# Output projection of 14 heads for three token tiles placed inside the last pair of attention heads, with other loads and fewer weight casts

### What does this kernel compute?

```python
# attention: 16 heads of 128, causal
q = (x @ Wq).reshape(b, s, H, Dh); k = (x @ Wk).reshape(b, s, H, Dh); v = (x @ Wv).reshape(b, s, H, Dh)
scores = where(mask, -inf, einsum('bqhd,bkhd->bhqk', q, k))
ctx = einsum('bhqk,bkhd->bqhd', softmax(scores / sqrt(Dh)), v).reshape(b, s, H * Dh)
x = layernorm(x + ctx @ Wo)
# feed-forward on flat = x.reshape(-1, 2048): 2 shared experts, 16 routed (top 4), inner width 1408
out = flat + sum over the shared experts of relu(flat @ w1) @ w2
vals, idx = top_k(sigmoid(flat @ centroids.T), 4)      # gating = vals / their sum
out = out + sum over routed experts e of gating[:, e] * (relu(flat @ w1[e]) @ w2[e])
x = layernorm(x + out)
```

### What was edited?

- The load of the output projection's weights, three x tiles (4, 5, 6) and the casts behind them are written at the start of the last pair of heads, and from its sixth unit on 14 of the 16 heads' part of those three tiles' projection is handed out as filler (4 x 3 x 14 matmuls), each sum added into x. The last two heads' part follows after attention.
- The five late x tiles are loaded two first, then one after each norm; the norm's statistics come from sums that the adds leave and from squares on ScalarE.
- Casts written ahead: 6 new ones inside the last projection; 27 becomes 20 and 29 becomes 20 in the two batches ahead of the first gather. The first-layer weights of expert 12 (11 units) are no longer cast ahead, but loaded straight. Filler of experts 11, 12, 14 and 15 goes from 64, 64, 128, 128 to 32, 32, 160, 160.

```diff
@@ -35,27 +35,28 @@
 NSLOT = 9
 PRE_ATTN = 6
 PRE_FIRST = 9
-PRE_WO = 27
-PRE_G0 = 29
+PRE_LAST = 6
+PRE_WO = 20
+PRE_G0 = 20
 
 ENGINES = ("sync", "gpsimd", "tensor", "vector", "scalar")
 
 SHARED = [(s, fc) for s in range(2) for fc in range(FCH)]
 GROUPS = [SHARED[0:4], SHARED[4:8], SHARED[8:10], SHARED[10:12], SHARED[12:14],
           SHARED[14:16], SHARED[16:18], SHARED[18:22]]
-FILL_AT = {0: 72, 3: 64, 7: 64, 11: 64, 12: 64, 13: 128, 14: 128, 15: 128}
+FILL_AT = {0: 72, 3: 64, 7: 64, 11: 32, 12: 32, 13: 128, 14: 160, 15: 160}
 PASS_STEPS = [[(0, 1), (2, 3), (4, 5), (6, 7), (8, 9), (10,)],
               [(0,), (1, 2), (3, 4), (5, 6), (7, 8), (9, 10)]]
 TURN_AT = {(0, 4): 0, (0, 9): 1, (1, 4): 5}
 PRE_EXPERTS = (0, 2, 4, 6, 8, 10, 14)
-PRE_LAST = 12
+PRE_HALF = 12
 
 
 def pre_units():
     units = [("w1", s, fc) for s, fc in GROUPS[1]] + [("w2", s, fc) for s, fc in GROUPS[1]]
     for e in PRE_EXPERTS:
         units += [("w1", 2 + e, u) for u in range(FCH)] + [("w2", 2 + e, u) for u in range(FCH)]
-    units += [(kind, 2 + PRE_LAST, u) for kind in ("w1", "w2") for u in range(FCH)]
+    units += [("w2", 2 + PRE_HALF, u) for u in range(FCH)]
     return units
 
 
@@ -410,6 +411,9 @@
                 sb.wait("gpsimd", "pe", w_done[kind])
                 w_ready[kind, g] = load_w(kind, g)
                 precast(PRE_ATTN if g > 1 else 0)
+            elif kind == "k":
+                sb.wait("gpsimd", "pe", w_done[kind])
+                precast(PRE_LAST)
 
         for _ in proj_group(0):
             pass
@@ -530,15 +534,61 @@
         chain = [0.6 + 0.00229 * kcount(i) for i in range(8)]
         per_unit = [160.0 * c / sum(chain) for c in chain]
 
+
+        EARLY = (4, 5, 6)
+        xtm_ready = {}
+        wo_marks = []
+
+        def wo_loads():
+            sb.wait("gpsimd", "pe", w_done["v"])
+            for dn in range(4):
+                wo_marks.append(sb.dma("gpsimd", (lambda e, dn=dn: e.dma_start(
+                    out=wo_sb[:, dn * 8192:(dn + 1) * 8192], in_=wo[:, dn * 8192:(dn + 1) * 8192]))))
+            precast(PRE_WO)
+            sb.wait("sync", "pe", w_done["v"])
+            for ti in EARLY:
+                xtm_ready[ti] = sb.dma("sync", (lambda e, ti=ti: e.dma_start(
+                    out=x_tm[ti], in_=xo[:, ti * 2048:(ti + 1) * 2048])))
+
+        def wo_early():
+            nonlocal pj_pos
+            ctx14 = ctx_evac_ac
+            for dn in range(4):
+                for ti in EARLY:
+                    bank = BK_P[pj_pos % 2]
+                    pj_pos += 1
+                    for cd in range(14):
+                        yield 1.0
+                        if cd == 0:
+                            sb.wait("tensor", *wo_marks[dn])
+                            sb.wait("tensor", "ac", ctx14)
+                            sb.wait("tensor", *pj_free[bank])
+                        m = sb.mm((lambda e, dn=dn, ti=ti, cd=cd, bank=bank: e.matmul(
+                            psum_bank(bank), ctx_sb[:, cd * 1024 + ti * 128: cd * 1024 + (ti + 1) * 128],
+                            wo_sb[:, dn * 8192 + cd * 512: dn * 8192 + (cd + 1) * 512],
+                            start=(cd == 0), stop=(cd == 13), skip_group_check=True)), cd == 13)
+                    sb.wait("vector", *m)
+                    sb.wait("vector", *xtm_ready[ti])
+                    xs = x_tm[ti][:, dn * 512:(dn + 1) * 512]
+                    pj_free[bank] = early_dv[ti] = sb.vec((lambda e, bank=bank, xs=xs: e.scalar_tensor_tensor(
+                        xs, psum_bank(bank), 1.0, xs, ALU.mult, ALU.add)))
+
+        early_dv = {}
+        EARLY_PER = 0.68
+
         units = [(g, jl, i) for g in range(8) for jl in range(2) for i in range(8)]
         prev = None
         for n, (g, jl, i) in enumerate(units):
             if jl == 0 and i == 0:
                 fill(1000)
                 fill_gen = proj_group(g + 1) if g < 7 else None
+                if g == 7:
+                    wo_loads()
+            if g == 7 and jl == 0 and i == 5:
+                fill_gen = wo_early()
             up = n % 3
             mstat = unit_scores(g, jl, i, up)
-            left = per_unit[i]
+            left = per_unit[i] if g < 7 else per_unit[i] * EARLY_PER
             if prev is not None:
                 fill(FILL_A)
                 unit_transpose(*prev, 0)
@@ -559,29 +609,28 @@
         unit_transpose(*prev, 0)
         unit_transpose(*prev, 8)
         half_pv(7, 1, 1)
+        fill(1000)
         proj_pe = w_done["v"]
 
         sb.wait("gpsimd", "pe", proj_pe)
-        wo_marks = []
-        for dn in range(4):
-            wo_marks.append(sb.dma("gpsimd", (lambda e, dn=dn: e.dma_start(
-                out=wo_sb[:, dn * 8192:(dn + 1) * 8192], in_=wo[:, dn * 8192:(dn + 1) * 8192]))))
-        precast(PRE_WO)
-
         attn_pe = sb.mark("pe")
         attn_dv = sb.mark("dv")
         attn_ac = sb.mark("ac")
 
 
         order = [4, 5, 6, 0, 1, 2, 3, 7]
-        xtm_ready = {}
-        for ti in order:
-            sb.wait("sync", "pe", proj_pe if ti in (4, 5, 6) else attn_pe)
-            if ti not in (4, 5, 6):
-                sb.wait("sync", "dv", attn_dv)
-                sb.wait("sync", "ac", attn_ac)
-            xtm_ready[ti] = sb.dma("sync", (lambda e, ti=ti: e.dma_start(
+        sb.wait("sync", "pe", attn_pe)
+        sb.wait("sync", "dv", attn_dv)
+        sb.wait("sync", "ac", attn_ac)
+        late_x = list(order[len(EARLY):])
+
+        def load_x_tile():
+            ti = late_x.pop(0)
+            xtm_ready[ti] = sb.dma("sync", (lambda e: e.dma_start(
                 out=x_tm[ti], in_=xo[:, ti * 2048:(ti + 1) * 2048])))
+
+        load_x_tile()
+        load_x_tile()
 
         wo_free = [("ac", s_free)] * 4
         wo_done = [None] * 4
@@ -662,27 +711,59 @@
                 sb.dma("sync", (lambda e, xs=xs, hf=hf: e.dma_start(
                     out=out[ti * 128:(ti + 1) * 128, hf * 1024:(hf + 1) * 1024], in_=xs)), pool="store")
 
...
+        def ln1_scale(n):
+
+            s4, q4, s1, q1, var, rinv, bcol, rinv2, bcol2 = ln1_cols(n)
+            sb.vchain(lambda e: e.reduce_sum(s1, s4, axis=AX.X))
...
+            sb.wait("scalar", *m)
+            m = sb.act(lambda e: e.activation(rinv, var, AF.Sqrt))
+            sb.wait("vector", *m)
+            sb.vec(lambda e: e.scalar_tensor_tensor(bcol, s1, -1.0 / D, rinv, ALU.mult, ALU.mult))
+            sb.vec(lambda e: e.tensor_scalar(rinv2, rinv, 2.0, None, ALU.mult))
+            m = sb.vchain(lambda e: e.tensor_scalar(bcol2, bcol, 2.0, None, ALU.mult))
+            return m, rinv, bcol, rinv2, bcol2
+
+        sq_mark = {}
+
         def wo_tile(n, ti, dns):
+            s4, q4 = ln1_cols(n)[0:2]
+            c0 = 14 if ti in EARLY else 0
             for dn in dns:
                 sb.wait("tensor", *wo_marks[dn])
                 sb.wait("tensor", "ac", ctx_evac_ac)
                 sb.wait("tensor", *wo_free[dn])
-                for cd in range(16):
+                for cd in range(c0, 16):
                     m = sb.mm((lambda e, dn=dn, cd=cd: e.matmul(
                         psum_bank(dn), ctx_sb[:, cd * 1024 + ti * 128: cd * 1024 + (ti + 1) * 128],
                         wo_sb[:, dn * 8192 + cd * 512: dn * 8192 + (cd + 1) * 512],
-                        start=(cd == 0), stop=(cd == 15), skip_group_check=True)), cd == 15)
+                        start=(cd == c0), stop=(cd == 15), skip_group_check=True)), cd == 15)
                 wo_done[dn] = m
                 sb.wait("vector", *m)
                 sb.wait("vector", *xtm_ready[ti])
+                if ti in EARLY:
+                    sb.wait("vector", *early_dv[ti])
                 xs = x_tm[ti][:, dn * 512:(dn + 1) * 512]
                 wo_free[dn] = sb.vec((lambda e, dn=dn, xs=xs: e.scalar_tensor_tensor(
-                    xs, psum_bank(dn), 1.0, xs, ALU.mult, ALU.add)))
-                ln_stats(ti, dn)
+                    xs, psum_bank(dn), 1.0, xs, ALU.mult, ALU.add, accum_out=s4[:, dn:dn + 1])))
+                sb.wait("scalar", *wo_free[dn])
+                sb.wait("scalar", "ac")
+                sq_mark[n] = sb.act(lambda e, dn=dn, xs=xs: e.activation(
+                    psum_bank(4), xs, AF.Square, accum_out=q4[:, dn:dn + 1]))
 
         def ln1_tile(n, ti):
             par = n % 2
-            m, rinv, bcol, rinv2, bcol2 = ln_scale(ti, True)
+            m, rinv, bcol, rinv2, bcol2 = ln1_scale(n)
             sb.wait("scalar", *m)
             sb.wait_all("scalar", u_freed[par])
             u_ready[ti] = sb.act(lambda e: e.activation(u_bf[par], x_tm[ti], AF.Identity, bias=bcol, scale=rinv))
@@ -693,6 +774,8 @@
             u_freed[par] = [st]
             x2_ready.append(sb.act(lambda e: e.activation(x_tm[ti], x_tm[ti], AF.Identity,
                                                           bias=bcol2, scale=rinv2)))
+            if late_x:
+                load_x_tile()
 
         u_stored = []
         x2_ready = []
@@ -727,14 +810,27 @@
```

(42 more changed lines are left out.)

### Where does the old version spend its time?

How to read it: one execution, slowest core, us unless ns; L and a number is a source line. 1 busy time by engine, 2 the same in 40 slices (tenths; PEclk the granted TensorE clock), 3 DMA queues, 4 the chain that set the end, 5 groups by cost and what they waited for, 6 DMA issues and landing times.

```text
span 2594.1 us, 36410 instructions; the slowest of 8 cores (2562.4 to 2594.1 us)
## 1 busy us (share of the span) xinstructions
PE 2189.2 (84%) x13371; PEld 1203.8 (46%) x13371; DVE 851.0 (33%) x1448; ACT 558.1 (22%) x834; POOL 378.1 (15%) x583
## 2 busy tenths in 40 slices
PE   5899999999999579887587888899988998789595
PEld 3555656646556234433334544445545544344231
DVE  0244444444443334572121111113201122436346
ACT  0034343343433432201001111111111111010015
POOL 1010110101110000101112221212222212102110
PEclk9899999999999779998788998999988999899897
DMA  9499999999995999999989999999999988999995
GB/s 160 75 115 120 121 119 117 119 119 121 119 119 90 164 154 146 165 117 152 147 202 189 268 190 271 188 261 186 273 201 262 193 237 183 208 275 223 202 231 202
DMA packets 121165, 454.47 MB, mean 175 GB/s; under 512 B 16866, under 2 KB 17378, under 8 KB 115328
## 3 DMA queue, kind: packets, MB, share of 16 engines
q0 software_dynamic: 80208, 300.15, 76.7%
q1 hardware_dynamic: 40752, 151.47, 18.2%
HBM read 659.38 MB, written 150.99 MB: 312 GB/s over the span
## 4 chain that ended last, share of the span: by engine, by line
PE 47%; DMA 39%; ACT 6%; issue 4%; DVE 2%; POOL 1%; another core or an unknown queue 0%; DVEq 0%; ACTq 0%; POOLq 0%; SPq 0%
DMA ar<-w2x 14%; DMA ar<-w1x 8%; PE PP L346 7%; PE PP L1253 7%; PE PP L365 6%; PE PP L1217 5%; DMA wpre<-w1x 5%; DMA wpre<-w2x 4%; DMA ar<-y_scr 4%; ACT ar L502 4%; PE PP L330 4%; PE PP L491 3%; PE PP L516 3%; PE PP L455 3%; PE PP L671 3%
## 5 line engine op out<-in xcount | busy, mean ns | idle before, releaser
L1217 PE MATMUL PP<-ar 128*128 128x256 bf16 (+1 forms) x2816 | 381.1, 294 | 59.4 <-DMA ar<-w1x 41.8
L1253 PE MATMUL PP<-ar 128*128 128x512 bf16 x1408 | 378.9, 408 | 25.2 <-DMA ar<-w2x 24.1
L1217 PEld LDWEIGHTS PP<-ar 128*128 128x128 bf16 x2816 | 279.4, 100 | 167.7 <-issue 80.3
L502 ACT COPY ar<-PP 128x1024 bf16<-128x1024 bf16 (+1 forms) x192 | 153.4, 799 | 442.6 <-PE PP L491 442.6
L849 PE MATMUL PP<-ar 128*128 128x512 bf16 x704 | 205.5, 407 | 49.8 <-DMA ar<-w2x 23.0
L346 PE MATMUL PP<-ar 128*128 128x512 bf16 x1024 | 241.3, 379 | 0.4 <-DMA ar<-wqkv 0.3
L365 PE MATMUL PP<-ar 128*128 128x256 bf16 x2048 | 241.5, 273 | 0.0
L865 DVE SCALAR_TENSOR_TENSOR ar<-PP,ar 128x512 f32<-128x512 f32 x256 | 169.5, 688 | 211.7 <-PE PP L849 206.9
L1253 PEld LDWEIGHTS PP<-ar 128*128 128x128 bf16 x1408 | 132.3, 103 | 229.6 <-issue 114.1
L1133 DVE COPY ar<-PP 128x960 bf16<-128x960 bf16 x96 | 56.0, 599 | 531.3 <-PE PP L1124 528.7
L461 DVE TENSOR_REDUCE st_sb<-PP 128x1 f32<-128x256 f32 (+7 forms) x128 | 173.7, 1357 | 137.9 <-PE PP L455 129.2
(11 more groups left out here) (129 smaller groups left out, 1813.1 us busy)
## 6 DMA issues: line engine op xcount, KB each, us to landing
ar<-wpre SPq DMA_DIRECT2D x184, 512.0 KB
ar<-w1x POOLq DMA_DIRECT2D x106, 512.0 KB
ar<-w2x POOLq DMA_DIRECT2D x106, 512.0 KB
wpre<-w1x POOLq DMA_DIRECT2D x92, 512.0 KB, 25.4
wpre<-w2x POOLq DMA_DIRECT2D x92, 512.0 KB, 24.6
ar<-y_scr SPq DMA_DIRECT2D x64, 512.0 KB
ar<-wqkv POOLq DMA_DIRECT2D x24, 1024.0 KB
ar<-xT POOLq DMA_DIRECT2D x8, 1024.0 KB
```

Source lines behind the costliest of these rows:

```text
L502: lambda e: e.copy(dst, tb[:, 0:nbl * 128].rearrange("p (kb n) -> p kb n", n=128)), "ac", 1)
L1217: m = sb.either("tensor", j, *[[(lambda e, dc=dc, w=w, bank=bank, cols=cols: e.matmul(psum_bank(bank)[:, 0:cols], w[:, dc * 128:(dc + 1) * ...
L1253: m = sb.mm((lambda e, fc=fc, w=w, po=po, t=t, dn=dn, end=end: e.matmul(psum_bank(2 * t + dn), Hr(fc)[:, t * 128:(t + 1) * 128], w[:, po * ...
```

### What were the times without the change?

| | before |
|---|---|
| median of 3 runs (lowest to highest) | 2604.33 us (2592.5 to 2604.79) |
| the profiled execution: its time, span of its slowest core | 2595.19 us, 2594.1 us |
| spans of the 8 cores | 2562.4 to 2594.1 us |
| moved by q0 / q1 | 300.15 MB / 151.47 MB |
| TensorE matmul busy, share of the span | 2189.2 us, 84% |
| DMA packets of the casting queue q0 / the plain queue q1, share of 16 engines | 76.7% / 18.2% |
| HBM read / written over the span | 659.38 MB / 150.99 MB |

### Faster or slower?

The edit saved 0.62% of the run time.

| | before | changed |
|---|---|---|
| median | 2604.09 us (2586.23 to 2786.51, 33 runs) | 2590.98 us (2574.57 to 2772.37, 33 runs) |
| ratio to before | | 0.9938, 95% interval 0.9919 to 0.9958 |
| profiled execution, spans of its 8 cores | 2562.4 to 2594.1 us | 2546.8 to 2579.4 us |

What follows compares the result with a forecast made beforehand. TensorE was taken to bind the projection after the last pair of heads, and full DMA engines to hold the first gather. Minus 37, minus 30 and 7 us of loss, taken as minus 60 us, gave 2543 us, range 2515 to 2578.

Steps and rivals of the forecast that it cites:

- That TensorE had room in the last pair of heads, bound the projection behind it, and that DMA held the first gather: Last pair to first gather: TensorE busy 8 to 11 us of 20, then binding; gather issues at 1229 us, behind casts.
- Minus 37 us for the moved matmuls: Output projection: 168 matmuls of 0.222 us each leave the stretch where TensorE binds, 37 us less.
- That the last pair would not grow: Last pair of heads: the moved matmuls fit in without lengthening it, its own work shrinking as the clock rises.
- Minus 30 us for the gather: First gather: with sixteen fewer casts ahead it issues once its list is there; 34 us less at most, say 30.
- 7 us of loss in the expert stage: Behind the first gather, where DMA is close to full: 7 us of loss in all.
- Eleven straight loads: Expert 12: f32 loads of 2.8 us each against 1.6 for bf16, 13 us more, some showing around expert 12.
- The strongest way to the other side: Straight loads and later filler starve TensorE, fill delays attention 20 us, gather still waits: 2620 us; slower had chance 0.05.

### Why the time came out above the forecast

The forecast was 61 us less, by 37 for matmuls moved out of the projection, 30 for an earlier first gather and 7 lost in the expert stage (which add up to 60); the ratio stands for 16. In the traces two steps fell short by about as much each: the moved matmuls together with the last pair that had to take them (23 us), and the loss in the expert stage (19 us). The main cause of the second, and the largest single one, is the new filler split.

- **That TensorE had room in the last pair of heads, bound the projection behind it, and that DMA held the first gather: right.** In two stretches of 20 us in the last pair it was busy 8 and 11 us at a granted clock of 0.75 and 0.59; with 168 matmuls on top it was busy 15 and 18 us there, at 0.93 and 1.00.
- **Minus 37 us for the moved matmuls: the mechanism right, the size wrong; this step failed.** When the token lists are there, the changed kernel is 15 us ahead. From the end of attention to the token lists it takes 252 us for 275, which is 23 less and not 37: with 8 of 64 matmuls left for each of three tiles, TensorE is soon ahead of the adds and waits 10.7 us for them in the profile after. The last pair itself took 7 us of that back, as the next point tells. With the early part alone taken out of the changed kernel the ratio is 1.0002 (0.9950 to 1.0054) for 0.9938, and the start on gathered tokens comes at 1218 us, for 1189 to 1193 in the five experiments that have the early part.
- **That the last pair would not grow: right in five experiments, wrong in the changed kernel's own profile.** The pair took 101 us before, 95 to 96 by the medians of five experiments with the same code there, and 108 (105 to 110 over the cores) in the profile of the changed kernel. There, on the slowest core, an early add held VectorE 11.53 us for its x tile, with the attention chain's maxima behind it, and the first early matmul started 25 to 31 us into the pair over the cores, for 24 to 25 in the experiments. In the experiment with the old filler two cores took 101 and 103 us and the others 95 to 96. Why this differs is not shown.
- **Minus 30 us for the gather: right.** From the list to the first turned tokens it took 41 us before and 10 after, in the changed kernel and in all its variants. So at the first gathered tokens the lead was 44 us, for 67 forecast.
- **7 us of loss in the expert stage: this step failed.** From the first gathered tokens to the end 26 us of the lead went, from 44 to 18 (the stretch grew from 1331 us to 1361). The main cause is the new filler split. By handing out 64 matmuls fewer in experts 11 and 12 it moved the phase of the shared experts' work, so that expert 14 began with a group's second layer. Each piece of that needs an add on VectorE, and at that time VectorE stands before the last four combine adds of expert 13, which wait for loads of stored expert rows. On every core TensorE stood 15 to 21 us at a time for one bank, a piece of the memory that takes its sums, and expert 14 took 125 us, not 97. With the old filler alone put back the kernel took 0.9808 of before (0.9773 to 0.9843), expert 14 took 97 us, and 7 us of lead went in the expert stage, as forecast (by the stretch 11, 1342 us for 1331). With 160 matmuls kept in expert 14 but started at the head of a group the kernel took 0.9838 (0.9804 to 0.9871), and expert 14 again 97 us. The new split costs some 19 us of that stage (1361 us against 1342), and 24 us where two kernels that differ in it alone ran on one chip (1.0084 against 0.9992, with expert 12 cast ahead). The ratios 0.9938 and 0.9808 are 34 us apart, but 13 of these were there before the expert stage (44 against 57 us of lead), and the two were not measured together. I had read the filler as amounts of TensorE time, and not asked which engine takes its results out.
- **Eleven straight loads: 13 us forecast, some of it showing; 17 to 24 us show.** Expert 12 takes 89 us for 72 before, though it has 32 filler matmuls fewer, and 65 with those units cast ahead again. TensorE waits 16.4 us there for the f32 units on the slowest core. The exchange is good all the same: casting them ahead again, with the old filler, put the ratio from 0.9808 to 0.9992. That is because the eleven casts then stand ahead of the second gather, for which TensorE waited 52.5 us on one core. Other places for them were not tried.
- **The strongest way to the other side** had four parts: straight loads that starve TensorE (17 to 24 us in expert 12, real), later filler that does (29 us in expert 14 and 13 in expert 15, real, but by way of VectorE), a fill that delays the attention chain by 20 us (7 longer in the changed kernel's profile, 5 to 6 shorter in the experiments), and a gather that still waits (it did not). The time did not come near its 2620 us, but the rival was on the right track on two of four, and I had given too little weight to it.

### What carries over to other kernels?

Filler work has a phase as well as an amount. Before the split is changed, ask which engine empties each piece, and what that engine waits for at that moment: here adds that waited for a DMA held the bank releases behind them, and TensorE, for 15 to 21 us. A gather or a load that others wait for belongs ahead of background casts in the issuing engine's order; sixteen fewer casts were worth 30 us at the first gather, and eleven more cost about 58 at the second. And a lead won early is to be followed event by event to the end: here 44 us of it were in the trace at the first gathered tokens and 18 at the end, and one line of constants accounts for some 19 of the 26 lost.

### What did the runs show of the hardware?

- Filling the idle slots of a latency-bound stretch made it shorter, not longer, where the loads were in time: 168 matmuls more in the last pair, and 95 to 96 us for 101. The granted clock was 0.75 and 0.59 before and 0.93 and 1.00 after, in two stretches of 20 us; that the chain's own matmuls, shorter at that clock, give the 5 to 6 us is argued, not isolated.
- f32-to-bf16 casts within device memory issued 4.4 to 7.1 us apart while other loads ran (512 KB each, at most four under way, the casts behind the first gather on one core of the kernel with 21 of them there). The second gather of the same issuing engine, written behind them, issued at 1288 us, 106 us after the first; with 10 casts there it issued 40 to 42 us after the first in the median of the cores.
- The same program text took 108 us for the last pair in one profile and 95 to 96 in five others. Seen beside it are an add that waited 11.53 us for a load and early matmuls that started up to 6 us later; whether they are the cause is not shown.
